# Window attention: transposes on array quarters, moved ahead of the output product, in a bank shared with the values

### What does this kernel compute?

```python
v  = group_norm(x, G=32)
Q, K, V = conv1x1(v, wq), conv1x1(v, wk), conv1x1(v, wv)        # 64 channels
Qw, Kw, Vw = to_win(Q), to_win(K), to_win(V)                    # (windows, 49, 64)
attn = softmax(einsum('nqc,nkc->nqk', Qw, Kw) * 64**-0.5)
ow = from_win(einsum('nqk,nkc->nqc', attn, Vw))
inv = bn_gamma / sqrt(bn_var + 1e-5)
out = x + conv1x1(ow, wo) * inv + (bn_beta - bn_mean * inv)
```

### What was edited?

It does three things. The four transposes of 128 x 128 become sixteen products of 49 x 49 with the identity, each on a quarter of the array, and they stand ahead of the output product instead of behind it. They write half of their results into a bank of their own and half into the bank of the values, so that values and transposes wait for each other's copies. On VectorE the subtraction follows the maximum at once, and the sum and the reciprocal move ahead of one residual each.

```diff
-        pt_ps = ps("pt_ps", [P, 512])
-        v_ps = ps("v_ps", [P, 512])
+
+        tv_ps = ps("tv_ps", [P, 2, 512])
...
@@ vector: step @@
                     maximum(g, k + SCORE_LEAD)
                     next(between, None)
-                if stat is not None:
-                    take_stats(*stat[:3], stat[3])
-                    next(between, None)
                 if there(k + SCORE_LEAD, last):
                     below_maximum(g, k + SCORE_LEAD)
                     next(between, None)
                 if stat is not None:
+                    take_stats(*stat[:3], stat[3])
+                    next(between, None)
+                if stat is not None:
                     take_stats(*stat[:3], stat[4])
+                    next(between, None)
+                if there(k + SCORE_LEAD, last):
+                    total(g, k + SCORE_LEAD)
                     next(between, None)
                 if there(k + OUTPUT_LEAD, last):
                     residual(g, k + OUTPUT_LEAD, 0)
                     next(between, None)
                 if there(k + SCORE_LEAD, last):
-                    total(g, k + SCORE_LEAD)
+                    inverse(g, k + SCORE_LEAD)
                     next(between, None)
                 if there(k + OUTPUT_LEAD, last):
                     residual(g, k + OUTPUT_LEAD, 1)
                     next(between, None)
-                if there(k + SCORE_LEAD, last):
-                    inverse(g, k + SCORE_LEAD)
...
@@ scalar: copy_probs, copy_values @@
-                                     pt_ps[:, :].rearrange("p (b t) -> p b t", t=PAD)[:, :, 0:TOK],
+                                     tv_ps[:, :, :].rearrange("p c (d t) -> p c d t", t=P)[:, :, :, 0:TOK],
...
-                nc.scalar.activation(vt[n % RING][:, :, :], v_ps[:, :].rearrange("p (b c) -> p b c", c=MID),
+                nc.scalar.activation(vt[n % RING][:, :, :], tv_ps[:, 1, :].rearrange("p (b c) -> p b c", c=MID),
...
@@ tensor @@
-            def transposes(g, n):
+            def transposes(g, n, end):
                 pe.wait_ge(norm_done, RING * g + n + 1)
-                if n > 0:
+
+                pe.wait_ge(v_copied, RING * g + min(n + VALUE_LEAD - TURN_LEAD + 1, end))
+                if n + VALUE_LEAD - TURN_LEAD >= end:
+
                     pe.wait_ge(pt_copied, RING * g + n)
+                pe.nop(nofuse=True)
                 for d in range(HALF):
-                    last = nc.tensor.transpose(pt_ps[:, d * P:(d + 1) * P],
-                                               pnorm[n % 2][:, 2 * d:2 * d + 2, :].rearrange("p a t -> p (a t)"),
-                                               id_sb[:, :])
+                    h, e = d // 2, d % 2
+                    for a in range(2):
+                        for c in range(2):
+                            rows = slice(PAD * c, PAD * c + TOK)
+                            last = nc.tensor.matmul(tv_ps[PAD * a:PAD * a + TOK, c, P * d:P * d + TOK],
+                                                    pnorm[n % 2][rows, 4 * h + 2 * e + a, 0:TOK], id_sb[rows, rows],
+                                                    start=True, stop=True)
                 last.then_inc(pt_done, 1)
...
@@ tensor: values @@
                 if n > 0:
                     pe.wait_ge(v_copied, RING * g + n)
+                if n > VALUE_LEAD - TURN_LEAD:
+
+                    pe.wait_ge(pt_copied, RING * g + n - (VALUE_LEAD - TURN_LEAD))
...
@@ tensor: step @@
                     attend(g, k + ATTEND_LEAD, end)
+                if there(k + TURN_LEAD, end):
+                    transposes(g, k + TURN_LEAD, end)
                 if there(k + OUTPUT_LEAD, end):
                     output(g, k + OUTPUT_LEAD)
-                if there(k + TURN_LEAD, end):
-                    transposes(g, k + TURN_LEAD)
```

More of the change, by code:

```diff
@@ L184, in w_ps @@
         def w_ps(n):
-            return (sc_ps[:, 0, 0:MID], sc_ps[:, 1, 0:MID], v_ps[:, 0:MID])[n]
+            return (sc_ps[:, 0, 0:MID], sc_ps[:, 1, 0:MID], tv_ps[:, 1, 0:MID])[n]
         def strip_of(g):
@@ L496, in _ @@
             link(nc.vector.tensor_reduce(tops[:, 1:2], sc_ps[:, 1, 0:MID], AX.X, ALU.max, apply_absolute_value=True))
-            nc.vector.tensor_reduce(tops[:, 2:3], v_ps[:, 0:MID], AX.X, ALU.max,
+            nc.vector.tensor_reduce(tops[:, 2:3], tv_ps[:, 1, 0:MID], AX.X, ALU.max,
                                     apply_absolute_value=True).then_inc(tops_ready, 1)
@@ L500, in _ @@
             dve.wait_ge(tops_turned, 1)
-            link(nc.vector.tensor_reduce(top[:, :], pt_ps[0:3, 0:P], AX.X, ALU.max))
+            link(nc.vector.tensor_reduce(top[:, :], tv_ps[0:3, 0, 0:P], AX.X, ALU.max))
             link(nc.vector.tensor_scalar(top[:, :], top[:, :], 1.0 / AMAX_RANGE, AMAX_RANGE, ALU.max, ALU.min))
@@ L527, in _ @@
             nc.vector.memset(sc_ps[:, :, :], 0.0).then_inc(sc_cleared, 1)
+            nc.vector.memset(tv_ps[:, :, :], 0.0).then_inc(sc_cleared, 1)
             with dve.Fori(1, TG) as g:
@@ L607, in copy_probs @@
                     act.wait_ge(o_done, OCTETS * g + n - 1)
-                nc.scalar.activation(pt[n % 2][:, :, :],
-                                     pt_ps[:, :].rearrange("p (b t) -> p b t", t=PAD)[:, :, 0:TOK],
+                nc.scalar.activation(pt[n % 2][:, :, :].rearrange("p (d c) t -> p c d t", c=2),
+                                     tv_ps[:, :, :].rearrange("p c (d t) -> p c d t", t=P)[:, :, :, 0:TOK],
                                      ACT.Copy).then_inc(pt_copied, 1)
@@ L715, in values @@
                     pair = [[part[j][:, slot + a, :] for part in (xh, xl)] for a in range(2)]
-                    last = split_products([v_ps[PAD * a:PAD * (a + 1), b * MID:(b + 1) * MID] for a in range(2)],
+                    last = split_products([tv_ps[PAD * a:PAD * (a + 1), 1, b * MID:(b + 1) * MID] for a in range(2)],
                                           pair, [(w_hi[2][:, :], w_lo[2][:, :])] * 2)
@@ L794, in _ @@
             pe.wait_ge(tops_ready, 1)
-            nc.tensor.transpose(pt_ps[0:3, 0:P], tops[:, :], id_sb[:, :]).then_inc(tops_turned, 1)
+            nc.tensor.transpose(tv_ps[0:3, 0, 0:P], tops[:, :], id_sb[:, :]).then_inc(tops_turned, 1)
             pe.wait_ge(powers_ready, 1)
@@ L801, in _ @@
             pe.wait_ge(w_split, 3)
-            pe.wait_ge(sc_cleared, 1)
+            pe.wait_ge(sc_cleared, 2)
             for k in range(-XN_LEAD, 0):
```

### Where does the old version spend its time?

One profiled execution on the slowest core, in us unless ns is written; L12 is line 12 of the kernel. 1 busy time (PEld: TensorE's weight loads), 2 busy tenths in 40 slices (PEclk: granted clock), 3 DMA queues, 4 the chain that ended last, 5 costly groups with the idle time before them and its releaser, 6 DMA issues.

```text
span 2340.3 us, 172213 instructions
## 1 busy us (share of the span) xinstructions
PE 2192.8 (94%) x73735; PEld 1744.1 (75%) x73735; DVE 1977.9 (85%) x4342; ACT 1886.7 (81%) x3077; POOL 1661.7 (71%) x1546
## 2 busy tenths in 40 slices
PE   0399999999999999999999999999999999999998
PEld 0278777777778777777877887778877788777886
DVE  8878898888988889888898888888888888877666
ACT  0388878888788887788878888888878888788886
POOL 1367777777677776677767777777767777777775
PEclk9999999999999999999999999999999999999999
DMA  9657777677677776677767777677777777455552
GB/s 346 263 210 285 284 267 278 260 288 288 254 282 275 284 285 260 257 289 288 284 252 282 285 283 286 260 262 285 283 268 278 270 284 285 179 193 192 192 191 111
DMA packets 110782, 611.30 MB, mean 261 GB/s; under 512 B 13088, under 2 KB 13408, under 8 KB 110688
## 3 DMA queue, kind: packets, MB, share of 16 engines
q1 hardware_dynamic: 110688, 610.42, 69.7%
HBM read 404.85 MB, written 205.52 MB: 261 GB/s over the span
## 4 chain that ended last, share of the span: by engine, by line
PE 84%; issue 8%; POOL 4%; DVE 3%; ACT 1%; SPq 0%; DVEq 0%; POOLq 0%; ACTq 0%; DMA 0%
PE qk_ps L679 23%; PE v_ps L679 15%; PE y_ps L765 13%; PE pt_ps L687 12%; PE qk_ps L749 11%; PE sc_ps L731 10%; POOL xl L279 2%; DVE moments L376 1%; POOL xh L285 1%; POOL pnorm L292 0%; DVE stats L474 0%; ACT qk L597 0%; ACT prob L601 0%; DVE os L427 0%; ACT ot L624 0%
## 5 line engine op out<-in xcount | busy, mean ns | idle before, releaser
L292 POOL TENSOR_TENSOR pnorm<-prob,rinv 128x392 f32<-128x392 f32 x512 | 432.2, 844 | 588.7 <-DVE rinv L416 588.7
L279 POOL TENSOR_TENSOR xl<-xn,xh 128x784 f16<-128x784 f32 x512 | 835.8, 1632 | 0.6
L427 DVE SCALAR_TENSOR_TENSOR os<-y_ps,bias,xs 128x392 f32<-128x392 f32 x1024 | 628.5, 614 | 12.4 <-PE y_ps L765 9.7
L365 DVE BATCH_NORM_STATS2 stats<-st 128x392 f32 (+1 forms) x992 | 543.5, 557 | 4.0 <-DMA st<-x_dram 3.7
L588 ACT ACTIVATE xn<-xs,gn 128x784 f32<-128x784 f32 x428 | 466.6, 1091 | 63.1 <-issue 63.1
L624 ACT ACTIVATE ot<-qk_ps 128x392 f32<-128x392 f32 x512 | 271.0, 529 | 289.9 <-PE qk_ps L749 289.9
L285 POOL CAST xh<-xn 128x784 f16<-128x784 f32 x512 | 438.9, 857 | 78.8 <-ACT xn L588 78.8
L397 DVE TENSOR_REDUCE smax<-sc_ps 128x8 f32<-128x392 f32 x512 | 289.1, 565 | 207.6 <-PE sc_ps L731 193.8
L765 PE MATMUL y_ps<-ot,woT 64*64 64x196 f32 x8192 | 461.6, 334 | 2.6 <-DVE os L427 1.8
L597 ACT ACTIVATE qk<-qk_ps 128x784 f32<-128x784 f32 x512 | 421.5, 823 | 34.1 <-PE qk_ps L679 19.2
L679 PE MATMUL v_ps<-w_hi,xl 128*64 128x64 f16 x8192 | 444.2, 196 | 0.0
(11 more groups left out here) (78 smaller groups left out, 3150.2 us busy)
## 6 DMA issues: line engine op xcount, KB each, us to landing
xs<-x_dram SPq DMA_DIRECT2D x256, 784.0 KB, 5.4
out_dram<-os SPq DMA_DIRECT2D x256, 784.0 KB, 3.7
st<-x_dram SPq DMA_DIRECT2D x248, 784.0 KB, 6.7
id_sb<-ident_dram SPq DMA_DIRECT2D x1, 64.0 KB, 4.0
wo_sb<-wo_dram SPq DMA_DIRECT2D x2, 32.0 KB, 3.5
wq_sb<-wq_dram SPq DMA_DIRECT2D x1, 32.0 KB, 5.4
wk_sb<-wk_dram SPq DMA_DIRECT2D x1, 32.0 KB, 5.0
wv_sb<-wv_dram SPq DMA_DIRECT2D x1, 32.0 KB, 4.5
```

Of the source, the lines that this page charges most:

```text
L279: nc.gpsimd.tensor_tensor(slots(xl[j], w), windows(xn[j], w), slots(xh[j], w), ALU.subtract).then_inc(xl_ready, 1)
L292: nc.gpsimd.tensor_tensor(pnorm[n % 2][:, :, 0:TOK], prob[n % 2][:, :, :], rinv[n % 2][:, :].unsqueeze(2).to_broadcast([P, PAIRS, TOK]), A ...
L365: ins = nc.vector.bn_stats(stats[:, strip, c, :], st[slot][:, c * QCOL:(c + 1) * QCOL])
L427: nc.vector.scalar_tensor_tensor(po, y_ps[h][:, 0:QCOL].rearrange("p (i c) -> p i c", i=WIN), bias[:, :], px, ALU.add, ALU.add).then_inc(y ...
```

### What were the times without the change?

| quantity | value |
|---|---|
| time, median of 3 | 2344.66 us |
| time of the profiled execution | 2342.14 us, span 2340.3 us |
| TensorE busy | 2192.8 us, 94% |
| VectorE, ScalarE, GpSimd busy | 1977.9 us (85%), 1886.7 us (81%), 1661.7 us (71%) |
| chain that ended last | PE 84%, issue 8%, POOL 4%, DVE 3%, ACT 1% |
| mean granted TensorE clock | 0.989 |
| first starts of TensorE in one step (us) | scores 1202.04, attention 1202.50, output 1202.98, transposes 1203.79, next projection 1204.38 |

### What was expected?

The prediction took TensorE to bound the kernel before and a new loop through ScalarE's copy the changed one: 0.35 us times 512 is 179 us, 2344.7 + 179 = 2524, less 24 gives 2500 us, range 2430 to 2550 us.

### Did it help?

The kernel now needs 7.9% more time.

The kernel with the change takes 2528.36 us (median of 4 runs, 2527.28 to 2530.26), the kernel before 2344.46 us in the runs beside them (2341.86 to 2345.48): ratio 1.0787, 95% interval 1.0768 to 1.0806. That is slower by 183.9 us, or 0.36 us for each of the 512 steps. The predicted time was 2500 us, the range 2430 to 2550 us.

What follows compares the result with a forecast made beforehand.

Steps and rivals of the forecast that it cites:

- The loop: Each step, attention product through ScalarE's copies and values to next attention product: 3.23 + 0.05 + 1.28 = 4.56 us, 0.35 us more.
- The deduction: At image changes: some losses should vanish in the longer step, so 24 us are taken off, giving 2500 us.
- The subtraction: VectorE's subtraction moved forward: no help, since the exponentials queue behind ScalarE's normalisation, which runs 1.10 us.
- What bounds the kernel before: Steady stretch of the kernel before: TensorE bounds the 4.21 us step, with ScalarE close behind.
- The gain of the quarters: Transposes on TensorE: quarters save at most 0.11 us per step, outside the loop that sets the step.
- The way to the other side: Transposes' copy lands in time, the values' wait is hidden, 0.11 us per step remain: 2289 us; chance of faster 0.09.

### Why was the prediction right, and where its steps missed?

The prediction said 2500 us, slower, and the measured time is 2528.36 us. The main cause of the measured loss is the one that it named: the values must wait for ScalarE's copy of the transposes because they share a bank, and that copy is ScalarE's last work of a step. With this wait alone put into the kernel before, the time was 2522.6 us instead of 2343.6 us, 179 of the 184 us.

- **The loop.** Said: from the attention product through ScalarE's copy of the attended values, normalisation, exponentials and copy of the transposes to the values and the next attention product, 4.56 us instead of 4.21 us. Measured: 4.63 us in most steps and 4.53 us in about every fourth, both in the kernel after and with the wait alone; the mean of the steps of under 4.7 us is 4.60 us. The term that was too small is the signal from the end of the copy to the first value product, put at 0.05 us without a row behind it; it is 0.14 to 0.15 us in most steps, 0.05 us in the others. ScalarE's part was 3.19 instead of 3.23 us, and values and scores took 1.29 instead of 1.28 us.
- **The deduction.** Said: 24 us come back at image changes, a size given without a sum. Measured: what the steps of over 5 us, most of them around image changes, take beyond an ordinary step fell from 66 to 52 us, by 14 us. The loss of 184 us is 31 us under 512 times 0.42 us, 215 us; the larger part of that comes from ordinary steps that are shorter than 4.63 us. That 24 us is near these 31 us is in part luck.
- **The subtraction.** Said: moving VectorE's subtraction forward does not help, since the exponentials queue behind the normalisation. In ordinary steps this held: with VectorE's old order put back the changed kernel has the same mean step of 4.60 us. The time was 2540 us, though, so the new order as a whole, in which the sum and the reciprocal moved as well, is worth about 12 us, and 11 of them lie in the steps of over 5 us. That was missed, and which of its moves does it stays open.
- **What bounds the kernel before.** Said: TensorE, with ScalarE close behind. This step missed. With 0.25 us a step less work on TensorE the kernel before went only to 2326 us, by 16 us instead of 128 us, and its step stayed at 4.21 us. A chain that runs over ScalarE sets the same step: attention product, copy of the attended values (0.82 us behind its start), normalisation (0.42), exponentials (0.99), copy of the transposes (0.51), copy of queries and keys (0.39), and the next attention product, whose banks that copy frees (1.08); the sum is 4.21 us. TensorE's own round is hardly shorter: where that copy had ended long before, in the changed kernel, the attention product started 0.40 us behind the scores, and in the kernel before 0.43 us, so ScalarE's chain held it by about 0.03 us a step. The profile showed TensorE at 100% in such stretches, as the recorded span of the scores, 0.58 us, covers a hold of this size. The Trainium skill says in "Perfetto Trace Analysis", section "Identifying the Most-Contended Engine", that the busy share of matmuls is no good measure of how close TensorE is to its limit; the trace agrees, with TensorE 100% busy from 1300 to 1400 us of the kernel before while ScalarE's chain set the step.
- **The gain of the quarters.** Said: at most 0.11 us a step. Measured: the sixteen products keep TensorE for 0.39 to 0.42 us in the changed kernel, the four whole-array transposes for 0.58 to 0.59 us, so 0.16 to 0.20 us less. The loop that sets the changed kernel's step does not hold the transposes, and its time shows no gain: the change with VectorE's old order took 2540.1 us, and the kernel before with nothing but the wait for the copy 2522.6 us. The Trainium skill says in "TensorEngine Tiling (Array Packing)", section "PSUM Bottleneck", that tiling speeds up TensorE but not the copies out of PSUM, which may then bind; here the copy of the transposes took 0.48 to 0.49 us before and after, and it is what the values wait for.
- **The way to the other side.** Said: if the copy lands in time, 2289 us, against which stood that transposes moved ahead of the output product would nearly overtake GpSimd. The second part held and was stronger than said. The place alone, in the kernel before, cost 106 us (2447.8 against 2341.8 us), and the changed kernel without the shared bank took 2436 us, with TensorE waiting 91.7 us for the probabilities. In the changed kernel this loop is hidden behind the longer one, which is why taking away one cause gave back only half of the loss. With ScalarE's normalisation moved behind the copy, which brings copy and exponentials forward at once, neither loop holds the ordinary step (mean 4.24 us) and the changed kernel took 2362.6 us, still 19 us over the kernel before; what these are was not separated.

### What carries over to other kernels?

Before two tiles are put into one bank, follow the engine that empties the bank through its whole step: what counts is not how long the copy takes but where it stands in that engine's order. Add up the loop that the new wait closes, by the distances between starts, and compare it with the step; where several loops lie within a few tenths of a microsecond of the step, shortening the work of one engine brings nothing, and taking away the longest loop only uncovers the next. A busy share of 100% on TensorE does not show that its work sets the pace: look for a product that always starts the same short time behind the end of another engine's copy.

### What did the runs show of the hardware?

- Sixteen fp32 products of 49 x 49 with the identity (32 records, two for each product), on four array quarters, kept TensorE for 0.39 to 0.42 us from start to the next work in the changed kernel, and for 0.44 to 0.48 us with the normalisation last on ScalarE. Four fp32 transposes of 128 x 128 kept it for 0.58 to 0.59 us. The quarters have eight times as many records and are still faster.
- The distance from the recorded end of a releasing instruction to the start of the TensorE product that it held differs by place. For the attention product behind the copy of queries and keys it was 0.25 to 0.29 us in every kernel in which that copy held it. For the transposes behind GpSimd's probabilities it was 0.05 to 0.08 us with the four whole-array ones and 0.23 to 0.26 us with the sixteen products in banks of their own. For the first value product behind ScalarE's copy it was 0.14 to 0.15 us in most steps and 0.05 us in about every fourth, in the same kernel.
- The granted TensorE clock stayed at 1.00 in a stretch in which TensorE was 90% busy with gaps of 0.41 us in each step (1300 to 1400 us of the kernel after), so the gaps cost their own length and no clock.
